# Stacks filled by direct transfers from the parts, and first scores on separate row halves of TensorE

## The diff under test

The parts are no longer stored to DRAM. Each of the 24 slot-and-head pieces of a batch is moved by a DMA of its own from `parts` into the stack; `parts` has two buffers. Head 0's stack lies on rows 0 to 47 with its maximum on row 48, head 1's on rows 64 to 111 with its maximum on row 112; the rows between are zeroed in `qs`. The first scores are four matmuls of 256 columns on 48 rows each, and each head has its own PSUM bank. The second scores contract over 113 rows in place of 98. The maxima are moved by two transfers in place of one. At the start, the residual of batch 0 stands ahead of the statistics of batch 1 in VectorE's list.

```diff
 HROWS = NSLOT * D
-SROWS = H2 * HROWS
+HBASE = 64
+KROWS = HBASE + HROWS + 1
...
-        mask_b = sb("mask_b", [P, 2, H2, P], BF16)
+        mask_b = sb("mask_b", [P, 2, P], BF16)
...
-        parts = sb("parts", [P, 2, 3, L], BF16)
+        parts = sb("parts", [P, 2, 2, 3, L], BF16)
...
+        def gap_words(r):
+
+            return qs[32:64, r].rearrange("p q t -> p (q t)").bitcast(F32)
...
-        NLOADS = 3
-        NSTORES = 2 * NSLOT
+        NMOVES = 2 * H2 * NSLOT
...
-            def store_part(b, part):
-
+            def move_part(b, part):
+
+                r = b % RING
                 sp.wait_ge(s[("part_cast", "part1_cast", "part2_ready")[part]], b + 1)
-                for side, of in enumerate((QP, KP)):
-                    for slot in range(NSLOT):
-                        if of[slot] == part:
-                            sp.dma_start(stack_d[b, side, :, slot], parts[:, side, part, :]).then_inc(s["parts_stored"], 16)
-
-            def fill_stacks(b):
-                sp.wait_ge(s["parts_stored"], NSTORES * 16 * (b + 1))
-                if b == 0:
-                    sp.wait_ge(s["stack_const0"], 1)
-                elif b < RING:
-                    sp.wait_ge(s["stack_const1"], b)
-                if b >= RING:
+                if part == 0 and b == 0:
+                    sp.wait_ge(s["stack_const0"], 2)
+                elif part == 0 and b < RING:
+                    sp.wait_ge(s["stack_const1"], 2 * b)
+                if part == 0 and b >= RING:
                     sp.wait_ge(s["scoresB"], 16 * (b - RING + 1))
-                r = b % RING
-                q_src, k_src = (stack_d[b, side].rearrange("c s p t -> (c s) (p t)") for side in range(2))
-                sp.dma_start(qs[0:SROWS, r].rearrange("r p t -> r (p t)"), q_src).then_inc(stack_in[r], 16)
-                for h in range(H2):
-                    rows = slice(h * HROWS, (h + 1) * HROWS)
-                    sp.dma_start(kd[rows, r, h].rearrange("r p t -> r (p t)"), k_src[rows]).then_inc(stack_in[r], 16)
+                for slot in range(NSLOT):
+                    for h in range(H2):
+                        rows, of = slice(HBASE * h + D * slot, HBASE * h + D * slot + D), slice(64 * h, 64 * h + 64)
+                        if QP[slot] == part:
+                            sp.dma_start(qs[rows, r], parts[of, b % 2, 0, part, :]).then_inc(stack_in[r], 16)
+                        if KP[slot] == part:
+                            sp.dma_start(kd[rows, r, h], parts[of, b % 2, 1, part, :]).then_inc(stack_in[r], 16)
+
+            def move_parts(b):
+                for part in range(3):
+                    move_part(b, part)
...
+                if RING <= step + AHEAD - 1 < B:
+                    move_parts(step + AHEAD - 1)
+                if 0 <= step + AHEAD < RING:
+                    move_parts(step + AHEAD)
                 if 2 <= step < 2 + E // 2:
                     load_experts(2 * (step - 2))
-                if 0 <= step + AHEAD - 1 < B:
-                    fill_stacks(step + AHEAD - 1)
-                if 0 <= step + AHEAD < B:
-                    store_part(step + AHEAD, 0)
-                    store_part(step + AHEAD, 1)
-                if 0 <= step + AHEAD < B:
-                    store_part(step + AHEAD, 2)
...
-                if b >= 1:
-                    act.wait_ge(s["parts_stored"], NSTORES * 16 * b)
-                nc.scalar.copy(parts[:, :, 0, :], qkf[:]).then_inc(s["part_cast"], 1)
+                if b >= 2:
+                    act.wait_ge(stack_in[(b - 2) % RING], NMOVES * 16 * ((b - 2) // RING + 1))
+                nc.scalar.copy(parts[:, b % 2, :, 0, :], qkf[:]).then_inc(s["part_cast"], 1)
...
-                act.dma_start(qs[SROWS:SROWS + H2, b % RING, 4 * half:4 * half + 4, :],
-                              mT[:, b % 2, half, :]).then_inc(s[f"m_in{half}"], 16)
+                for h in range(H2):
+                    row = h * HBASE + HROWS
+                    act.dma_start(qs[row:row + 1, b % RING, 4 * half:4 * half + 4, :],
+                                  mT[4 * h:4 * h + 4, b % 2, half, :]).then_inc(s[f"m_in{half}"], 16)
...
-                nc.vector.tensor_reduce(negm[:, b % 2, :, :, j],
-                                        psA[:, n % 2].rearrange("p q (h k) -> p q h k", h=H2),
+                nc.vector.tensor_reduce(negm[:, b % 2, :, :, j].rearrange("p q h -> p h q"),
+                                        psA[:, n % 2].rearrange("p h (q k) -> p h q k", q=2),
                                         AX.X, ALU.max, negate=True).then_inc(s["rowmax"], 1)
...
                         residual(0)
                         part2_first(0)
+                        ln1_stats(1)
...
-                    if j == 1 and has(step + AHEAD + 1):
+                    if j == 1 and step > -AHEAD and has(step + AHEAD + 1):
                         ln1_stats(step + AHEAD + 1)
...
                 for qt in range(2):
-                    nc.tensor.matmul(psA[:, n % 2, qt, :].rearrange("p (h k) -> p h k", h=H2),
-                                     qs[0:SROWS, r, j, qt * P:(qt + 1) * P], kd[0:SROWS, r, :, j, :], start=True, stop=False)
-                    off = (1 - qt) * P
-                    last = nc.tensor.matmul(psA[:, n % 2, qt, :].rearrange("p (h k) -> p h k", h=H2)[:, :, off:off + P],
-                                            ident_b[:], mask_b[:, qt], start=False, stop=True)
+                    for h in range(H2):
+                        rows = slice(h * HBASE, h * HBASE + HROWS)
+                        nc.tensor.matmul(psA[:, n % 2, h, qt * L:(qt + 1) * L], qs[rows, r, j, qt * P:(qt + 1) * P],
+                                         kd[rows, r, h, j, :], start=(qt == 0), stop=False)
+                for h in range(H2):
+                    last = nc.tensor.matmul(psA[:, n % 2, h, P:P + L], ident_b[:], mask_b[:].rearrange("p q k -> p (q k)"), start=False, stop=True)
                 last.then_inc(s["scoresA"], 1)
...
-                    last = nc.tensor.matmul(psB[:, kt, h * L:(h + 1) * L], kd[0:SROWS + H2, r, h, j, kt * P:(kt + 1) * P],
-                                            qs[0:SROWS + H2, r, j, :], start=True, stop=True)
+                    last = nc.tensor.matmul(psB[:, kt, h * L:(h + 1) * L], kd[0:KROWS, r, h, j, kt * P:(kt + 1) * P],
+                                            qs[0:KROWS, r, j, :], start=True, stop=True)
```

More of the change, by code:

```diff
@@ L75, in sem @@
             return ctx.enter_context(nc.semaphore(name))
-        stack_d = nc.dram_tensor("stack_d", [B, 2, H2 * D, NSLOT, NPAIR, L], BF16, kind="Internal").ap()
         mod_d = nc.dram_tensor("mod_d", [B, 5 * P], F32, kind="Internal").ap()
@@ L240, in adaln_attention_moe @@
             "ln1_steps veps_ok rstd_ok stack_const0 stack_const1 vx_zero vx_ones "
-            "xn_ready xnT_ps hT_ready qk_ps qkf_ready part_cast part1_cast resid_ready part2_ready parts_stored v_ps v_ready "
+            "xn_ready xnT_ps hT_ready qk_ps qkf_ready part_cast part1_cast resid_ready part2_ready v_ps v_ready "
             "scoresA rowmax half_max mT_ps mT_ready emin_ready m_in0 m_in1 "
@@ L362, in fill_vx @@
                 nc.scalar.copy(v, zero_f[:].broadcast_to([P, v.shape[1]])).then_inc(s["vx_zero"], 1)
-            act.wait_ge(s["pair_ready"], 1)
+            act.wait_ge(s["pair_ready"], 2)
             nc.scalar.copy(stack_words(0), one_pair[:].rearrange("p (h o) -> p h o", o=1).broadcast_to([P, H2, NPAIR * L // 2])).then_inc(s["stack_const0"], 1)
             act.wait_ge(s["zero_ready"], 1)
+            nc.scalar.copy(gap_words(0), zero_f[32:64].broadcast_to([32, NPAIR * L // 2])).then_inc(s["stack_const0"], 1)
             fill_vx(0)
@@ L392, in cast_part @@
                 act.wait_ge(s["qkf_ready"], 2 * b + 2)
-                if b >= 1:
-                    act.wait_ge(s["parts_stored"], NSTORES * 16 * b)
-                nc.scalar.copy(parts[:, :, 0, :], qkf[:]).then_inc(s["part_cast"], 1)
+                if b >= 2:
+                    act.wait_ge(stack_in[(b - 2) % RING], NMOVES * 16 * ((b - 2) // RING + 1))
+                nc.scalar.copy(parts[:, b % 2, :, 0, :], qkf[:]).then_inc(s["part_cast"], 1)
             def cast_part1(b):
                 act.wait_ge(s["resid_ready"], b + 1)
-                nc.scalar.copy(parts[:, :, 1, :], resid[:]).then_inc(s["part1_cast"], 1)
+                nc.scalar.copy(parts[:, b % 2, :, 1, :], resid[:]).then_inc(s["part1_cast"], 1)
             def m_copy(b, half):
@@ L404, in m_copy @@
                 if b >= 2:
-                    act.wait_ge(s[f"m_in{half}"], 16 * (b - 1))
+                    act.wait_ge(s[f"m_in{half}"], 32 * (b - 1))
                 nc.scalar.copy(mT[:, b % 2, half, :], psM[0:8, 0:P].bitcast(BF16)).then_inc(s["mT_ready"], 1)
@@ L551, in _ @@
             pool.wait_ge(s["consts"], 1)
-            nc.gpsimd.tensor_scalar(one_pair[:], ident[:, SROWS:SROWS + H2], ONE_PAIR, 0.0, ALU.mult, ALU.add).then_inc(s["pair_ready"], 1)
```

(18 more changed lines are left out.)

## What the kernel has to compute

```python
# x: (8, 256, 128); 16 heads of 8, windows of 128; 8 experts, top 2
mod = (silu(c) @ wmod).reshape(8, 6, 1, 128)          # sa, ca, ga, sb, cb, gb
ga, gb = (sign(g) * maximum(abs(g), 0.25) for g in (ga, gb))
h = layernorm(x) * (1 + ca) + sa
q, k, v = heads(h @ wq + bq), heads(h @ wk + bk), heads(h @ wv + bv)
# a query of a window sees the keys at a distance of at most 128 (band);
# scores for window n use keys of windows n-1, n, n+1, zero-padded
probs = softmax(where(band, q @ k.T / sqrt(8), -inf))
x = x + ga * ((probs @ v) @ wo + bo)
h = layernorm(x) * (1 + cb) + sb
w, sel = top_k(h @ gate, 2)                            # softmax over the two
x = x + gb * sum_over_selected(w * (silu(h @ w1) * (h @ w3)) @ w2)
```

## Baseline

| what | before |
|---|---|
| time, median of 3 runs | 351.13 us (351.12 to 351.22) |
| the profiled execution | 353.61 us, its span 351.8 us |
| TensorE busy, all of the span | 279.9 us (80%) |
| VectorE, ScalarE, GpSimd busy | 228.1, 185.0, 181.3 us |
| first scores, matmul of 512 columns (L1131) | 128 x 401 ns |
| mask matmul of 256 columns (L1134) | 128 x 284 ns |
| second scores (L1156) | 256 x 277 ns |
| row maxima (L813) | 64 x 1223 ns |
| stores of parts to DRAM | 96 of 64.0 KB, 2.5 us from issue to landing |
| loads of the stacks | 8 of 384.0 KB, 6.2 us; 16 of 192.0 KB, 6.6 us |

### Its profile

The page is one execution under the profiler, slowest core; times in us unless marked ns, Lnnn a source line. Parts: engine busy times, 40 slices in busy tenths (PEclk is TensorE's granted clock), DMA queues, the critical chain, the costliest instruction groups (busy, mean ns, idle before and its releaser), DMA issues. The chain is left out here.

```text
span 351.8 us, 6860 instructions
## 1 busy us (share of the span) xinstructions
PE 279.9 (80%) x2281; PEld 205.8 (58%) x2281; DVE 228.1 (65%) x573; ACT 185.0 (53%) x406; POOL 181.3 (52%) x269
## 2 busy tenths in 40 slices
PE   3448799999998999999854254999999999999300
PEld 2125354555554555655333134999999999999200
DVE  5547878788888799887236894455555455554074
ACT  7322476867676767566720014455556655555150
POOL 4210136355756466657751025377777777775221
PEclk9999899999999999999895555899999999999855
DMA  3665453959495865400000001011111111112282
GB/s 92 171 163 137 113 136 78 259 130 267 128 278 127 253 160 140 112 1 18 1 17 15 16 0 35 19 48 52 48 47 53 47 46 54 47 46 39 73 219 89
DMA packets 38162, 33.18 MB, mean 94 GB/s; under 512 B 4472, under 2 KB 32136, under 8 KB 38128
## 3 DMA queue, kind: packets, MB, share of 16 engines
q1 hardware_dynamic: 35152, 27.17, 29.1%
q0 software_dynamic: 2496, 5.12, 5.5%
q10 hardware_dynamic: 480, 0.47, 0.4%
HBM read 21.71 MB, written 10.96 MB: 93 GB/s over the span
## 5 line engine op out<-in xcount | busy, mean ns | idle before, releaser
L813 DVE TENSOR_REDUCE negm<-psA 128x4 f32<-128x1024 f32 x64 | 78.2, 1223 | 16.6 <-PE psA L1134 15.5
L425 ACT ACTIVATE probs<-psB 128x512 f32<-128x512 f32 x128 | 71.2, 594 | 23.5 <-PE psB L1156 23.0
L583 POOL TENSOR_SCALAR_AFFINE_SELECT probs<-probs 128x512 f32<-128x512 f32 x64 | 39.2, 637 | 44.7 <-ACT probs L425 44.7
L694 POOL DMA_INDIRECT y_d<-kd,sca_idx x39 | 45.1, 1156 | 23.1 <-ACT kd L491 23.1
L1290 PE MATMUL psA<-kd,probs 128*128 128x128 f32 x416 | 53.3, 284 | 0.0
L1131 PE MATMUL psA<-kd,qs 96*128 96x512 bf16 x128 | 48.4, 401 | 5.2 <-DMA kd<-stack_d 3.7
L1290 PEld LDWEIGHTS psA<-kd,probs 128*128 128x128 f32 x416 | 51.2, 201 | 0.0
L689 POOL DMA_INDIRECT kd<-h_d,gat_idx x39 | 38.2, 981 | 18.5 <-PE psO L1282 9.4
L1156 PE MATMUL psB<-qs,kd 98*128 98x256 bf16 x256 | 45.9, 277 | 1.6 <-ACT probs L425 1.3
L1300 PE MATMUL psM<-probs,kd 128*128 128x128 f32 x312 | 41.3, 275 | 0.4 <-ACT kd L491 0.4
L1176 PE MATMUL psO<-probs,vx 128*32 128x256 f32 x512 | 38.0, 395 | 0.3 <-POOL probs L583 0.3
(11 more groups left out here) (185 smaller groups left out, 404.6 us busy)
## 6 DMA issues: line engine op xcount, KB each, us to landing
stack_d<-parts SPq DMA_DIRECT2D x96, 64.0 KB, 2.5
w_sb<-in_L_ffn_experts_w_dram SPq DMA_DIRECT2D x12, 512.0 KB, 6.0
qs<-stack_d SPq DMA_DIRECT2D x8, 384.0 KB, 6.2
kd<-stack_d SPq DMA_DIRECT2D x16, 192.0 KB, 6.6
mod_sb<-mod_d SPq DMA_DIRECT2D x8, 320.0 KB, 4.5
probs<-y_d SPq DMA_DIRECT2D x8, 256.0 KB, 4.6
h_d<-h SPq DMA_DIRECT2D x8, 128.0 KB, 2.0
out_dram<-probs SPq DMA_DIRECT2D x4, 256.0 KB, 2.3
```

Of the source, the lines that this page charges most:

```text
L425: nc.scalar.activation(probs[:, kt, n % PRING], psB[:, kt, :].rearrange("p (h q) -> p h q", h=H2), ACT.Exp).then_inc(s["exped"], 1)
L583: nc.gpsimd.affine_select(out=u, in_=u, compare_op=ALU.is_ge, fill=0.0, base=0, pattern=[[0, 2 * H2], [-sign, P]], channel_multiplier=sign ...
L694: pool.indirect_dma_start(y_d, bass.IndirectOffsetOnAxis(ap=sca_idx[:, n:n + 1], axis=0), ys[:, r], None).then_inc(scattered[r], 16)
L813: nc.vector.tensor_reduce(negm[:, b % 2, :, :, j], psA[:, n % 2].rearrange("p q (h k) -> p q h k", h=H2), AX.X, ALU.max, negate=True).then ...
```

## Forecast, written ahead of the run

The prediction took TensorE to bound a full-pipeline step of about 18 us, and the queue the start. From 351.1 us it took off 5.6 over seven steps and 1.5 at the start: 344.0 us, range 336 to 352.

## Measured

The edit cost 3.5% of the run time.

The changed kernel takes 364.09 us (median of 10 runs, 360.91 to 365.70) against 351.17 us for the kernel before in the same runs: ratio 1.035, 95% interval 1.0315 to 1.0384. It is 13 us slower. The profiled execution took 365.3 us, with a span of 363.4 us.

What follows compares the result with a forecast made beforehand.

Steps and rivals of the forecast that it cites:

- A move costs 0.43 us to issue: Queue at the start: 24 moves at about 0.43 us, a stack load's issue price, end at 22.1; scores start at 24.4.
- the bad case: Moves at the stores' 0.64 us: they end at 27.1, the start is 3.5 us later, 24 issues take 18 us and bind.
- the predicted gain of 1.5 us there: Start of the kernel: first scores at 24.4 us in place of 25.96, so -1.5 us.
- 24 issues and the landing fit in a step: Queue in steady state: 24 issues, 10.3 us, and 2.5 us to land fit in a step of about 18 us.
- The prediction's own bad case, 355 us: Moves at 0.65 us or more bind every step at about 18.1 us, start 3.5 us later; slower had chance 0.14.
- Each pair saves up to 0.22 us: First scores on TensorE: the two heads' matmuls overlap on separate row halves, saving up to 0.22 us a pair, 1.7 a step.
- ScalarE's second small transfer gives part of that back: ScalarE issues two small transfers of 0.78 us for one; with VectorE's dependences this cuts the step gain to 0.8 us net.
- The residual ahead of the statistics: Start, VectorE's order: the residual coming ahead of the statistics matters little, since the queue is the limit.

## Review

### Why the prediction was wrong

**The main cause.** The change made the kernel 13 us slower, 364.09 in place of 351.17 us, because it puts 24 transfers for each batch on one in-order queue, and each takes about 0.655 us to issue, at 16 KB as at 32 KB. That is 15.7 us of issues a batch and 18.8 us with 3.1 us of other issues; the turn shown took 19.3 us, since some issues took longer. Before the change the steps took 13.0 to 19.6 us. What shows it: with 16 moves in place of 24 the kernel took 351.84 us; with all 24 at half their size, fewer bytes than those 16, it took 364.32 us; with the 24 moves alone on the kernel before, 363.12 us (5 to 14 us of cost by the interval). With one transfer of the maxima in place of two beside the 24 moves, TensorE waited for the moves before all 8 batches, 17.5 us in all, and the kernel took 362.66 us. But the moves are not the only cost of this size: with the stores and loads put back and the rest of the change kept, the kernel still took 363.46 us, because of the second transfer of the maxima (350.88 us without it), which is told below. The Trainium skill (Trainium Kernel Development and Optimization, Key Constraints) says that DMAs from several queues share the same 16 DMA engines and that spreading the issue over engines only saves issue time. By the trace, issue time is just what was short: the DMA engines were 52% busy while the queue had no pause. Spreading the issues over several queues was not tried.

**"A move costs 0.43 us to issue": the step that failed.** The prediction priced a move like a load of the stack (0.89 us for two) and named the stores' 0.64 us as the bad case. The moves took 0.613 us, and 0.655 from start to start. The store of a part was the nearer relation: by the kernel's code it too writes rows of the parts in pieces of 512 B, and it was the dearer one. Why such an issue costs more than a load's was not tested. So the start came at 29.68 us in place of 24.4, and the predicted gain of 1.5 us there became a loss of 3.7.

**"24 issues and the landing fit in a step": wrong by the same price, and by a term left out.** The prediction's own bad case, 355 us, had the right mechanism and too small a size. It counted the moves and the landing, 18.1 us a step, but not what else is in the queue: the experts' weights, the modulation rows and the store of h, 3.1 us. The landing it need not have counted, since the queue goes on issuing meanwhile (it had no pause at 121.52 us, where the next batch's moves begin). And it took every step as 18 us. The first step took 13.01 us before, and the 15.7 us of moves made it 15.87; the last took 16.25 and became 19.36: 2.9 and 3.1 us lost, beside 3.7 at the start. Steps 2 to 5 last 19.1 to 19.7 us by the turn of 19.3 us, which loses 1.3 and 0.8 us where a step took 17.77 and 18.51 us, and next to nothing where it took 19.0 or 19.6. In the last step the moves account for about 2.2 us by an estimate from their last issue; in the profile a wait of 1.80 us for the maxima and a stretch of 3.9 us at a mean granted clock of 0.56 made it so long, and with one transfer of the maxima the step took 19.40 us with a wait of 2.42 us for the moves at its end.

**"Each pair saves up to 0.22 us": right in kind, half in size.** Matmuls on separate row halves do overlap: four of 256 columns take 0.32 us where two of 512 take 0.44 (the part of a pair's 0.67 us that their columns make up, beside the mask's). The Trainium skill (TensorE: Matmul & The Clock Gate, The mechanism) says that tiles of the array on different row groups overlap; the trace agrees in part, since full overlap would give 0.22 us by the column price of the kernel before. Why half is missing was not tested. The mask's 0.22 us stays, so a pair goes from 0.67 to 0.55 us. And little of this reaches the end: with the stores and loads kept and one transfer of the maxima, the kernel took 350.88 us against 351.87, ratio 0.9962 (0.9939 to 0.9986). Its steps gained 1.6 us together, where 0.8 us each, 5.6 in all, was predicted, and its first scores started 1.8 us later.

**"ScalarE's second small transfer gives part of that back": far too small.** It was folded into a net gain of 0.8 us a step. Measured beside the stores and loads, taking it away brought 363.46 down to 350.88 us. Adding it to the kernel before brought 352 up to 357.98 (5 us by the ratio, 1.0139); why it costs less there than beside the split scores stays open. ScalarE stood 1.3 us in place of 0.6 at each copy (17.2 us in 13 against 9.4 in 15), and the second scores, which wait for the maxima to land, stood still 4.1 us in place of 0.3. These waits make up only part of the 12.6 us; the profile with two transfers also had a step of 24.44 us at a mean granted clock of 0.86, where the one with a single transfer took 19.26 us at 1.00, so 5.2 us are lost in this step alone. The profile of the kernel before with two transfers has the same step at 24.94 us and 0.86, the one with 16 moves and two transfers at 22.91 us and 0.85. How much of this is the clock and how much the waits ahead of it was not separated. In the changed kernel this second cost is almost wholly hidden behind the first: 364.09 with two transfers, 362.66 with one. The two costs do not add. I read this as both holding the same steps, with the longer one deciding. Undoing only one of them left the time near 363 us either way: 363.46 without the moves, 362.66 without the second transfer.

**The residual ahead of the statistics** did start 1.5 us earlier (13.64 to 12.16 us), and gained nothing, since the queue issued its first move at 12.15 us. The low clock at the start is a consequence and not a cause: TensorE waited 8.70 us for the first stack and then ran at 0.65 of its clock on average (at 1.2 GHz in place of 2.4 for part of the stretch), but the end of step 0 was set by the next 4.54 us wait for moves. With one transfer of the maxima the same step took 15.92 us at a mean granted clock of 0.89, against 15.87 us at 0.72 here: the clock cost next to nothing in it.

```profile
18.00:26.00 8.00, 2.06 (x8) 1.31 (x6) 3.81 (x14) 2.07 (x4) 1.24 (x3) 0.54 0.22 51
26.00:40.00 14.00, 9.35 (x54) 4.03 (x54) 8.28 (x14) 2.38 (x5) 0.69 (x1) 0.65 0.22 50
```

### What to carry to other kernels

Before replacing a store and a load by many direct moves, add up all that one queue issues in one turn of the pipeline, the unrelated transfers too, and set it beside the shortest steps: here 24 x 0.655 = 15.7 us against a first step of 13.01 us, and with the 3.1 us of other issues 18.8 us against a last one of 16.25 us. Take the issue price from the transfer with the most similar pattern, not from the cheapest. When an experiment that undoes the suspected cause brings nothing back, look for a second cost of the same size beneath it: one small transfer more at each of 16 places on a compute engine cost 12.6 us beside the stores and loads, and only undoing both costs in turn showed it.

### What the runs showed of the hardware that was not expected

- The time to issue a transfer hardly depends on its size: 626 ns for a move of 16 KB, 613 ns for one of 32 KB, about 600 ns for the 64 KB stores before, 581 ns for a transfer of one head's maxima (2 KB), 518 ns for the one that carries both (4 KB). The stack's loads of 192 KB, from DRAM, were cheaper, 425 ns.
- Four matmuls of 256 columns on alternating row halves took 0.32 us, where 0.44 us is the price without overlap and 0.22 us the price with full overlap.
- A second transfer of 2 KB for each half batch, 16 in all, cost 12.6 us beside the stores and loads with split scores, 5 us beside them with the scores as before, 2.6 to 4.5 us beside 16 moves, and 1.4 us beside 24 moves where the queue held the step. DMA traffic alone does not order these: the first two have the same stores and loads.
